# Leaving four blocks out of a graph kernel's last tile, taking two running sums through PSUM, and loading the bias columns later

## What was changed

Three edits. First, `in_tail` names the last four blocks of the last tile; POOL no longer gathers them, PE no longer sums them, and DVE builds no one-hots for them nor for the tile behind the last. The loops of POOL, PE, ACT and DVE end one pass earlier, and that pass is written out, so that the tile's number is known there. Second, "k4" on ACT copies k2n and writes its square into the two halves of bank B5 in PSUM; "sum" adds from there, and "kq" waits for the sums instead of k2. Third, the five loads of bias columns move behind the index copies on ACT.

```diff
@@ -61,6 +61,7 @@
 U_AT = 3
 AHEAD = 8
 MSLOT = TB // MS
+TAIL_TB = TB - 4
 PSLOT = 2 * TB // PS
 
 
@@ -78,6 +79,11 @@
 PE_AT_0 = ((5, 11, 13, 18, 20, 22),) + PE_AT[1:]
 ACT_AT_0 = ((7, 11, 13, 13, 14, 15, 21),) + ACT_AT[1:]
 DVE_AT_0 = ((6, 9, 13, 13, 15, 18, 21, 22),) + DVE_AT[1:]
+
+
+def in_tail(t, b):
+
+    return isinstance(t, int) and t == T - 1 and b >= TAIL_TB
 
 
 def shared_got(four, place):
@@ -117,6 +123,7 @@
               for q in range(QUARTERS)]
 FIRST = [bs[0] for bs in IN_QUARTER]
 LAST = [bs[-1] for bs in IN_QUARTER]
+assert min(lo for lo, _ in WIN[TAIL_TB:]) >= TAIL and TB - RB < TAIL_TB
 assert FIRST[2] > LAST[0] + 1 and FIRST[3] > LAST[1] + 1 and FIRST[0] == 0 and LAST[3] == TB - 1
 
 
@@ -541,7 +548,7 @@
                     if b % RB == 0 and (not isinstance(t, int) or t):
                         pool.wait_ge(s["blocks_used"], (t - 1) * TB + b + RB)
                         pool.sem_inc(s["batches"], 1)
-                    if b == SHARED and place > 0:
+                    if b == SHARED and place > 0 or in_tail(t, b):
                         continue
                     pool.indirect_dma_start(ring[:, b, :], None, own,
                                             bass.IndirectOffsetOnAxis(ap=idx_now[:, parity, b:b + 1], axis=0),
@@ -551,9 +558,11 @@
             def gather_all(own):
                 indices(0, 0)
                 gather(0, 0, own)
-                with pool.Fori(0, T // 4) as k:
+                with pool.Fori(0, T // 4 - 1) as k:
                     for place in range(4):
                         gather(4 * k + (1 + place), 1 - place % 2, own, k, place)
+                for place in range(4):
+                    gather(T - 4 + place, 1 - place % 2, own, T // 4 - 1, place)
 
             pool.wait_ge(s["flag_ready"], 1)
             general = pool.value_load(flag[0:1, 0:1])
@@ -665,13 +674,6 @@
             ln_hi(1)
             ln_sd(3)
             ln_hi(2)
-            with nc.allow_non_contiguous_dma(reason="biases as columns"):
-                for col, tile in ((s_b1.rearrange("(h p) -> p h", p=P), b1_col[:, 0:H]),
-                                  (e_b1.rearrange("e p -> p e"), b1_col[:, H:H + EX]),
-                                  (s_b2.rearrange("(a p) -> p a", p=P), b2_col[:, 0:1]),
-                                  (e_b2.rearrange("e p -> (e p)").rearrange("(h q) -> q h", h=H), b2_col[:, 1:1 + H]),
-                                  (b_qkv[2 * D:3 * D].rearrange("(h p) -> p h", p=P), bv_col[:, :])):
-                    act.dma_start(tile, col).then_inc(s["bias_in"], 16)
 
 
             for c in range(4, NC_P):
@@ -687,6 +689,13 @@
                                           banks[k][:, 0:nb * P].rearrange("p (b c) -> p b c", c=P)
                                           [:, :, o * T:(o + 1) * T], ACT.Copy)
                 last.then_inc(s["turned_s"], 1)
+            with nc.allow_non_contiguous_dma(reason="biases as columns"):
+                for col, tile in ((s_b1.rearrange("(h p) -> p h", p=P), b1_col[:, 0:H]),
+                                  (e_b1.rearrange("e p -> p e"), b1_col[:, H:H + EX]),
+                                  (s_b2.rearrange("(a p) -> p a", p=P), b2_col[:, 0:1]),
+                                  (e_b2.rearrange("e p -> (e p)").rearrange("(h q) -> q h", h=H), b2_col[:, 1:1 + H]),
+                                  (b_qkv[2 * D:3 * D].rearrange("(h p) -> p h", p=P), bv_col[:, :])):
+                    act.dma_start(tile, col).then_inc(s["bias_in"], 16)
 
 
             act.wait_ge(s["turned_k"], 5)
@@ -701,7 +710,8 @@
             def hi_part(t, q):
 
                 n0 = q * BANK_N
-                act.wait_ge(s["blocks_used"], t * TB + LAST[q] + 1)
+                last_b = min(LAST[q], TAIL_TB - 1) if in_tail(t, LAST[q]) else LAST[q]
+                act.wait_ge(s["blocks_used"], t * TB + last_b + 1)
                 if q == 0 and (not isinstance(t, int) or t):
                     act.wait_ge(s["w_done"], t)
                 for h in range(H):
@@ -728,7 +738,8 @@
                     act.activation(stat[:, 5:6], stat[:, 4:5], ACT.Sqrt).then_inc(s["m_nb"], 1)
                 elif step == "k4":
                     act.wait_ge(s["m_k2n"], m + 1)
-                    act.activation(k4, k2n, ACT.Square).then_inc(s["m_k4"], 1)
+                    act.activation(B5[:, 0:D], k2n, ACT.Copy)
+                    act.activation(B5[:, D:2 * D], k2n, ACT.Square).then_inc(s["m_k4"], 1)
                 else:
                     act.wait_ge(s["m_qt"], m + 1)
                     if later:
@@ -809,9 +820,11 @@
 
             g_and_p(L1, 0, 0, ACT_AT_0)
             g_and_p(L1 + 1, 1, 0, ACT_AT_0)
-            with act.Fori(1, J2) as j:
+            with act.Fori(1, J2 - 1) as j:
                 g_and_p(2 * j + L1, 0, PS * j)
                 g_and_p(2 * j + (L1 + 1), 1, PS * j)
+            g_and_p(T - 2, 0, PS * (J2 - 1))
+            g_and_p(T - 1, 1, PS * (J2 - 1))
             for k in STEPS:
                 p_act(T - 1, k)
 
@@ -1075,6 +1088,8 @@
 
             def next_hot(t, b):
 
+                if in_tail(t, b + AHEAD):
+                    return
                 if b == 0:
                     keys(t, AHEAD, TB, 2 * t + 2)
                 if b == TB - AHEAD:
@@ -1142,9 +1157,9 @@
                 else:
                     if later:
                         dve.wait_ge(s["m_sum"], m)
-                    dve.tensor_tensor(k2n_sum, k2n_sum, k2n, ALU.add)
                     dve.wait_ge(s["m_k4"], m + 1)
-                    dve.tensor_tensor(k4_sum, k4_sum, k4, ALU.add).then_inc(s["m_sum"], 1)
+                    dve.tensor_tensor(k2n_sum, k2n_sum, B5[:, 0:D], ALU.add)
+                    dve.tensor_tensor(k4_sum, k4_sum, B5[:, D:2 * D], ALU.add).then_inc(s["m_sum"], 1)
 
             M_AT = {1: "xt", 2: "xn", 4: "k", 9: "sum"}
             WEIGHTS_AT = [0, 1, 2, 3, 4, 5, 6, 7, 8, 9, 11, 12, 14, 15, 16]
@@ -1337,9 +1352,11 @@
 
             g_and_p(L1, 0, 0, DVE_AT_0, u_late=False)
             g_and_p(L1 + 1, 1, 0, DVE_AT_0)
-            with dve.Fori(1, J2) as j:
+            with dve.Fori(1, J2 - 1) as j:
                 g_and_p(2 * j + L1, 0, PS * j)
                 g_and_p(2 * j + (L1 + 1), 1, PS * j)
+            g_and_p(T - 2, 0, PS * (J2 - 1))
+            g_and_p(T - 1, 1, PS * (J2 - 1))
             u_part(T - 1)
             for k in STEPS:
                 p_dve(T - 1, k)
@@ -1416,7 +1433,11 @@
             def agg(t, b, four, place):
 
                 lo, hi = WIN[b]
-                if b == SHARED // RB * RB:
+                if in_tail(t, b):
+                    return
+                if in_tail(t, b + RB - 1):
+                    pe.wait_ge(got[b // RB], (t + 1) * RB * 16 - (TB - TAIL_TB) * 16)
+                elif b == SHARED // RB * RB:
                     pe.wait_ge(got[b // RB], shared_got(four, place))
                 elif b % RB == 0:
                     pe.wait_ge(got[b // RB], (t + 1) * RB * 16)
@@ -1469,7 +1490,7 @@
                 elif step == "kq":
                     pe.wait_ge(s["m_xnt"], m + 1)
                     if later:
-                        pe.wait_ge(s["m_k2"], m)
+                        pe.wait_ge(s["m_sum"], m)
                     mm(B5[:, :], ones16[:, :], bias16[:, 0:2 * D], start=True, stop=False)
                     for h in range(H):
                         for w, part in ((0, 0), (1, 0), (2, 1)):
@@ -1614,9 +1635,11 @@
             g_and_p(L1 + 1, 1, 0, L1 // 4, 1, PE_AT_0)
             g_and_p(L1 + 2, 0, PS, L1 // 4, 2)
             g_and_p(L1 + 3, 1, PS, L1 // 4, 3)
-            with pe.Fori(1, J2 // 2) as j:
+            with pe.Fori(1, J2 // 2 - 1) as j:
                 for place in range(4):
                     g_and_p(4 * j + (L1 + place), place % 2, 2 * PS * j + PS * (place // 2), j + L1 // 4, place)
+            for place in range(4):
+                g_and_p(T - 4 + place, place % 2, PS * (J2 - 2 + place // 2), T // 4 - 1, place)
             p_pe(T - 1, STEPS[0])
             relations(T - 1)
             for k in STEPS[1:]:
```

## The computation

```python
xn  = layernorm(x)
agg = segment_sum((xn @ W_rel[r])[src, edge_type], dst)      # relational sums
x1  = x + relu(agg + xn @ W_self + bias) + mix(xn)
out = x1 + ffn(layernorm(x1))                                # shared MLP and 2 of 4 experts
# mix: q, k, v = xn @ W_qkv + b_qkv, q and k centered; k2 = k*k / sum(k*k) per node,
#      divided by its norm over all nodes (so sums of k2 and of k2*k2 over the nodes are needed);
#      q2 alike, but normed per node; (v + q2 @ (k2^T v) / sqrt(N)) @ W_out + b_out
```

## Where the time went without the edit

| | |
|---|---|
| median of 3 runs | 2282.23 us (2274.08 to 2283.35) |
| profiled execution | 2279.51 us, span 2277.9 us |
| PE busy | 1971.7 us, 87% |
| POOL busy | 1675.5 us, 74% |
| DVE busy | 1248.2 us, 55% |
| ACT busy | 708.2 us, 31% |
| gathers (L546) | 1679, 970 ns in the mean, median 953 ns |
| one-hots (L1072) | 1723, 350 ns in the mean |

### Profiler output for the unedited kernel

How to read it: one execution, slowest core, us unless ns; L and a number is a source line. 1 busy time by engine, 2 the same in 40 slices (tenths; PEclk the granted TensorE clock), 3 DMA queues, 4 the chain that set the end, 5 groups by cost and what they waited for, 6 DMA issues and landing times.

```text
span 2277.9 us, 53286 instructions
## 1 busy us (share of the span) xinstructions
PE 1971.7 (87%) x18212; PEld 1627.2 (71%) x18212; DVE 1248.2 (55%) x4432; ACT 708.2 (31%) x1762; POOL 1675.5 (74%) x1754
## 2 busy tenths in 40 slices
PE   0368888888878889999999998998998999999997
PEld 0256666666657668787877787887787787787786
DVE  6566545645554565554554554565465455455553
ACT  4532223322222332333333332333233233233332
POOL 4577777777777777777777777777777777777771
PEclk9979999989999999999999999999999999999998
DMA  7655444444444444444444444444444444444441
GB/s 239 211 148 149 132 132 145 143 129 136 145 136 131 144 143 123 137 126 121 138 125 122 135 126 122 129 135 122 126 138 122 127 136 123 126 133 127 126 132 31
DMA packets 156587, 305.96 MB, mean 134 GB/s; under 512 B 37106, under 2 KB 100059, under 8 KB 156046
## 3 DMA queue, kind: packets, MB, share of 16 engines
q0 software_dynamic: 81104, 224.11, 34.6%
q1 hardware_dynamic: 73603, 78.44, 10.6%
q10 hardware_dynamic: 1630, 0.04, 0.0%
HBM read 270.52 MB, written 31.96 MB: 133 GB/s over the span
## 4 chain that ended last, share of the span: by engine, by line
PE 51%; POOL 21%; issue 10%; DVE 8%; DMA 6%; ACT 3%; DVEq 0%; POOLq 0%; SPq 0%; ACTq 0%
POOL ring L546 21%; PE bank L1453 13%; PE bank L1434 12%; PE bank L1456 6%; DMA ring<-table,idx_now 5%; PE bank L1448 3%; PE bank L1573 2%; PE bank L1476 2%; DVE hot L1072 2%; PE bank L1552 1%; PE bank L1568 1%; DVE s_lo L1091 1%; PE bank L1598 1%; PE bank L1587 1%; PE bank L1582 1%
## 5 line engine op out<-in xcount | busy, mean ns | idle before, releaser
L546 POOL DMA_INDIRECT ring<-table,idx_now x1679 | 1629.0, 970 | 505.2 <-issue 460.6
L1434 PE MATMUL bank<-hot,ring 128*128 128x256 f16 (+10 forms) x9408 | 781.6, 236 | 147.8 <-DMA ring<-table,idx_now 102.7
L1434 PEld LDWEIGHTS bank<-hot,ring 128*128 128x128 f16 x9408 | 673.6, 99 | 223.4 <-issue 73.7
L1072 DVE TENSOR_SCALAR hot<-iota,key_now,hot_v 128x272 f16<-128x272 f16 (+8 forms) x1723 | 512.5, 350 | 20.6 <-PE bank L1434 3.5
L1453 PE MATMUL bank<-wr,s_hi 128*128 128x256 f16 x3136 | 373.7, 279 | 0.0
L1453 PEld LDWEIGHTS bank<-wr,s_hi 128*128 128x128 f16 x3136 | 315.8, 101 | 58.8 <-issue 9.6
L708 ACT ACTIVATE s_hi<-bank 128x512 f16<-128x512 f32 x392 | 212.0, 593 | 289.9 <-PE bank L1434 286.1
L1091 DVE SCALAR_TENSOR_TENSOR s_lo<-s_hi,bank 128x512 f16<-128x512 f16 x392 | 250.4, 679 | 38.4 <-ACT s_hi L708 38.3
L1456 PE MATMUL bank<-wr,s_lo 128*128 128x256 f16 x1568 | 187.2, 273 | 0.0
L1100 DVE SCALAR_TENSOR_TENSOR u_g<-bank,x_g 128x256 f32<-128x256 f32 x49 | 20.6, 421 | 299.0 <-PE bank L1456 291.4
L1456 PEld LDWEIGHTS bank<-wr,s_lo 128*128 128x128 f16 x1568 | 153.4, 98 | 17.7
(11 more groups left out here) (252 smaller groups left out, 1984.3 us busy)
## 6 DMA issues: line engine op xcount, KB each, us to landing
ring<-table,idx_now POOLq DMA_INDIRECT x1679, 2.8
work<-table SPq DMA_DIRECT2D x49, 128.0 KB
xnt_d<-work SPq DMA_DIRECT2D x49, 128.0 KB
xnt_g<-xnt_d SPq DMA_DIRECT2D x49, 128.0 KB
q2nt_d<-work SPq DMA_DIRECT2D x49, 128.0 KB, 1.9
work<-q2nt_d SPq DMA_DIRECT2D x49, 128.0 KB
x_g<-x SPq DMA_DIRECT2D x48, 128.0 KB
u_d<-u_g SPq DMA_DIRECT2D x48, 128.0 KB
```

Of the source, the lines that this page charges most:

```text
L546: pool.indirect_dma_start(ring[:, b, :], None, own, bass.IndirectOffsetOnAxis(ap=idx_now[:, parity, b:b + 1], axis=0), oob_is_err=False)\
L1072: dve.tensor_scalar(hot[:, b % OH, 0:w], iota16[:, lo * R:hi * R], key_now[:, b:b + 1], hot_v[:, b % BLOCKS:b % BLOCKS + 1], ALU.is_equal, ...
L1434: last = mm(banks[2 * (q % 2) + h][:, (l - q * BANK_N) * R:(r - q * BANK_N) * R], ring[:, b, part * D + h * P:part * D + (h + 1) * P], hot ...
```

## Timing with the edit

New time over old: 0.9936, so faster.

The changed kernel takes 2264.6 us in the median (four runs, 2263.7 to 2269.5), the kernel before beside it 2282.8 (2274.1 to 2285.0). The ratio over all these runs is 0.9936 (95% interval 0.9918 to 0.9954): 14.6 us less, 10.5 to 18.7. Forecast were 2262 and a range of 2256 to 2274. On another chip, beside the last experiments, the ratio of the same kernel was 0.9945 (0.9926 to 0.9964).

The account below looks back on a forecast made before the run. POOL, issuing the gathers one behind the other, was taken as the bound, not PE. From the profiled 2279.5 us, 2279.5 - 11 - 2.3 - 4.5 = 2261.7, so 2262 us; range 2256 to 2274.

Parts of the forecast that it names:

- Part 1: Tiles 1 to 16: sums read through PSUM no longer lengthen POOL's gathers; 11 us gained, range 9 to 14.
- (c): Rival for the gathers beside the sums: the adds are not what lengthens them, nothing gained there; 2273 us, chance 0.04.
- (b): Rival in the gathers of tiles 1 to 16: L1120 lies on a gather's start in every chunk; 2272 us, chance 0.12.
- Part 2: Start: moved bias loads let x chunk 6 arrive earlier, so DVE's L853 beats POOL's L496; -2.3 us, bounds -3.1 and +0.8.
- Part 3: Last tile: four gathers fewer, POOL ends 5.0 us earlier, "relations" starts 4.5 us earlier; 1.2 at the lower clock.
- Part 4: Last pass of each loop written out on POOL, PE, ACT and DVE: zero, at worst below 1 us.
- (a): Rival at the start: DVE loses the race to POOL, or moved packets hold up the last store; 2265 us, chance 0.31.
- (d): Rival ahead of tile 0: moved bias loads land late and DVE waits; 45 us late gives 2292 us, chance 0.03.

## Looking back

### Why the prediction was right

**Part 1, forecast -11: right in cause, and in size partly by luck.** Alone it is -11.2 us (8.2 to 14.4). That two operands in SBUF hold up the gather is shown from both sides: turned back to SBUF in the changed kernel the long gathers return, and added to a stage that has next to none they make it 24.4 us longer, from PSUM not at all. With this (c) falls, and with it the inference of the Trainium skill, "SBUF — State Buffer", section "Who interferes with whom", that an add with both inputs in SBUF doesn't stall descriptor generation: no run here agrees with it. Rival (b) falls too: L1120 (L1135 after) stands beside one gather above 1.2 us in tiles 2 to 16, and the gathers that start under it take some 2 us more in all, after as before, and not 13.

The luck is in the two levels whose difference was forecast. Tiles 1 to 16 were to go from 707.4 to 696.3 us. The four other profiles with these adds in SBUF have 710.1 to 712.5, and those without have 700.0 to 701.6, 1.278 us a gather after and not "near 1.27". Both levels were some 4 us too low, so the difference held. The profiled pair shows only 7.3 us there, because tile 1 was short in the execution of before: 45.2 us, and 46.7 to 47.3 in the thirteen other profiles. In tiles 2 to 16, where 18 of the 23 gathers above 1.2 us had the pair on them, it is 9.1. Against this, tile 0 was long in the same execution, 50.65 us, and takes 46.9 to 49.0 in the others whichever edits they have; its 3.0 us belong to no part. So the 15.8 us of the pair are 3.0 that nobody forecast and 12.8 of 17.8 that were.

**Part 2, forecast -2.3: the size holds (-2.7, 0.2 to 5.2), and the race was won as told, but one number was read as a property of the kernel.** The 0.32 us by which DVE lost is one execution's; the start of before also wins. With the loads moved DVE was ahead in all ten profiles, by 0.17 to 0.85 us. In the profiled pair chunk 6 came 0.4 us earlier, where 0.6 was forecast, and 0.6 more came from POOL's pass, which began later; the prediction names that and gives it no size. The 0.8 us that the moved packets were to cost at the last store don't show: POOL's copy came 3.0 us earlier, by the 3.1 of the multiply. Freeing ACT's queue was worth nothing by itself, as said: in the run that only reorders DVE the first gather starts as early.

**Part 3, forecast -4.5: right, -5.2 (2.1 to 8.4) alone.** The wait for the batch is gone and l3 starts right behind h2g. h2g came forward, as the prediction left open: l3 starts 8.9 to 9.1 us behind the last gather in five of seven profiles with this tail, where 10.0 were forecast; that the missing one-hots are why isn't shown. The term that was off in the first profile is the clock: I priced 3.3 us for l3 and mix at the lower level and didn't expect it; from l3 to the hi half of relations the two profiles of the changed kernel take 8.36 and 5.45 us, 2.9 apart. In six other profiles with this tail and without anything put ahead of l3 it did not happen. But the clock of the last chunk counts as well, and the prediction has no term for it: in the two runs with added adds it takes 23.4 and 23.5 us from the end of "relations" to the end of the span, with a granted clock of 0.68 and 0.70 up to the last matmul, and 21.3 in the second profile of the changed kernel, with 0.79. So the tails of five of the six, those without small matmuls in the last chunk, came to 46.4 to 50.1 us with l3 at full clock.

**Part 4, forecast 0: nothing seen.** Tiles 17 to 47 take 1343.9 us before and 1344.2 after; it wasn't run by itself.

**Rivals (a) and (d).** With the loads moved, (a) didn't come to pass in any profile; (d) neither, DVE never stood at the wait for the bias loads. What stays open: the three parts alone come to 11.2 + 2.7 + 5.2 = 19.1 us, the whole to 14.6 and 12.5 in two comparisons. The run with the copies in SBUF has parts 2 and 3 together, and 4.1 us instead of 7.9, so the lack is rather in these two. The intervals, some 3 us a part and 4 of the whole, allow the difference; parts 2 and 3 by themselves weren't run together.

### What to carry to other kernels

Where GpSimd's gathers set the pace, look at the start of each long one: an add of two SBUF tensors on VectorE that lies there can hold it until the add is over, and one copy into PSUM on an engine with time to spare takes that away. A small instruction that starts within 0.3 us of a long one that can hold it up is a coin toss, not a cost: look at more than one profile of the kernel before, and put an order in the program. What a tail gains is known to no better than the clock that its matmuls happen to get, here some 3 us.

### What the runs showed that I had not expected

A gather that is held up mostly ends 0.82 to 0.83 us behind the last add that lies on its start (902.88 and 296.85 above), not a whole 0.95 behind it. In the run with 384 adds in SBUF 107 gathers that started under such an add took over 1.0 us, and 89 of them ended so. An add that begins just behind the gather's start can still hold it, but need not: of 34 that began up to 0.19 us behind it, 17 made the gather 1.24 to 1.49 us long, and beside the other 17 it took 0.95 to 1.03. What decides isn't shown. At the start of the kernel the order decides over 3.3 us: the small multiply 0.02 us ahead of POOL's pass took 0.17 us, 0.12 behind it 3.48.
